# Row scores crossed with column scores, and small ring drains moved off VectorE in cross-attention

## The edit

In a unit with two row scores, one of each parity, the six matmuls are now issued as column (0, 0), column (0, 1), row of parity 0, column (1, 1), row of parity 1, column (1, 0); before, the four column scores came first and the two row scores behind them. The signal to ScalarE stands on the last column score in both. Between the first and last steps of the stage, the maxima, the sums and the turned result are copied out of the ring by ScalarE, behind the exponential of their unit, and the sums are then inverted (a power of -1) and multiplied by GpSimd from SBUF. The output stays with VectorE. Drains are now counted by two semaphores, and a writer waits for the one that belongs to the use three before. The maxima of group 0 ahead of the first batch and the sums, turn and output behind the last one stay with VectorE.

```diff
+def cross_drains():
+
+    kinds = ["scores"] * (XA + 1 + EARLY)
+    for b in range(B):
+        for g in range(G):
+            for kt in range(KT):
+                kinds += [kind for kind, a in cross_ring(g, kt, b == 0, b == B - 1)]
+    counts, drains = [0, 0], []
+    for kind in kinds + ["output"] * 3:
+        i = int(kind in ("maxima", "sums", "turn"))
+        counts[i] += 1
+        drains.append((i, counts[i]))
+    return drains
+
+
+DRAINS = cross_drains()
+
+
+def wait_drained(eng, sems, use):
+    i, count = DRAINS[use]
+    eng.wait_ge(sems[i], count)
+
+
+def vector_drains(uses):
+    return sum(1 for i, count in DRAINS[:uses] if i == 0)
...
-                        pe.wait_ge(drained, use - 2)
+                        wait_drained(pe, both, use - 3)
...
+                def sums(use, r, groups, u):
+
+                    pe.wait_ge(evac, groups)
+                    wait_drained(pe, both, use - 3)
+                    for t in range(TT):
+                        mm = pe.transpose(ring[r][:, t * P:(t + 1) * P], u[:, t * P:(t + 1) * P], ident[:])
+                    mm.then_inc(filled, 1)
+
+                def turn(use, r, groups, sums_use=None):
+                    pe.wait_ge(normed, groups)
+                    if sums_use is not None:
+                        wait_drained(pe, both, sums_use)
+                    wait_drained(pe, both, use - 3)
+                    for t in range(TT):
+                        mm = pe.transpose(ring[r][:, t * P:(t + 1) * P], y[:, t, :], ident[:])
+                    mm.then_inc(filled, 1)
...
+                def columns_wait(b, u, first):
 
                     g, kt = divmod(u, KT)
                     if kt == 0:
                         pe.wait_ge(m_in[g], (b + 1) * 32)
                     if not (first and u < 2):
                         pe.wait_ge(exped, b * UNITS + u - 1)
+
+                def columns_part(u, j, par):
+                    g, kt = divmod(u, KT)
                     m = P if kt < KT - 1 else LAST
+                    rows = slice(HALF * par, HALF * par + KROWS + MP)
+                    return pe.matmul(S[0:m, u % 2, par, j * T:(j + 1) * T],
+                                     kb[g][rows, j, kt * P:kt * P + m], qb[g][rows, j, :],
+                                     start=True, stop=True)
+
+                def scores_columns(b, u, first):
+
+                    columns_wait(b, u, first)
                     for j in range(2):
                         for par in range(2):
-                            rows = slice(HALF * par, HALF * par + KROWS + MP)
-                            mm = pe.matmul(S[0:m, u % 2, par, j * T:(j + 1) * T],
-                                           kb[g][rows, j, kt * P:kt * P + m], qb[g][rows, j, :],
-                                           start=True, stop=True)
+                            mm = columns_part(u, j, par)
                     mm.then_inc(scored, 1)
+
+                def crossed_scores(b, u, first, row_score):
+
+                    columns_wait(b, u, first)
+                    columns_part(u, 0, 0)
+                    columns_part(u, 0, 1)
+                    row_score(0)
+                    columns_part(u, 1, 1)
+                    row_score(1)
+                    columns_part(u, 1, 0).then_inc(scored, 1)
...
+                            crossed = len(rows) == 2 and [cross_banks()[a][3] for a, ahead in rows] == [0, 1]
+                            if crossed:
+                                crossed_scores(b, u, first, row_score)
+                            elif not tail or u == (G - 2) * KT:
+                                scores_columns(b, u, first)
+                            if not crossed:
+                                for n in range(len(rows)):
+                                    row_score(n)
+                            k += len(rows)
...
+                sums(AFTER, AFTER % 3, NG, ub[(G - 1) % 2])
+                turn(AFTER + 1, (AFTER + 1) % 3, NG, AFTER)
+                output(AFTER + 2, (AFTER + 2) % 3, AFTER + 1)
...
+                def copy_out(kind, use, r, g, loads, i):
+
+                    act.wait_ge(filled, use + 1)
+                    if kind == "maxima":
+                        act.wait_ge(m_in[g], loads * 32)
+                        act.copy(mrows[:], ring[r][:].bitcast(BF16)[0:2 * MC, 0:P]).then_inc(copied, 1)
+                    elif kind == "sums":
+                        act.copy(ub[i][:], ring[r][:, 0:T]).then_inc(copied, 1)
+                    else:
+                        act.copy(yT[:].rearrange("p t q -> p (t q)"), ring[r][:, 0:T]).then_inc(copied, 1)
...
+                        for kind, a in cross_ring(g, kt, first, last):
+                            if kind in ("maxima", "sums", "turn"):
+                                copy_out(kind, use + k, (start_bank(first) + k) % 3, g, b + 1, (g - 1) % 2)
+                            k += 1
...
+                def normalise(use, n, g):
+
+                    part = ub[g % 2][:].rearrange("p (q h c) -> p q h c", q=TT, h=4)
+                    wait_drained(pool, both, use)
+                    pool.tensor_tensor(rec[g % 2][:], part[:, :, :, DK], inverse[:], ALU.pow)\
+                        .then_inc(inverted, 1)
+                    pool.wait_ge(inverted, n + 1)
+                    pool.tensor_tensor(
+                        y[:, :, 4 * DK * g:4 * DK * (g + 1)].rearrange("p q (h d) -> p q h d", h=4),
+                        part[:, :, :, 0:DK], rec[g % 2][:].unsqueeze(3).broadcast_to([P, TT, 4, DK]),
+                        ALU.mult).then_inc(normed, 1)
...
+                                if kind == "sums":
+                                    normalise(use + k, b * G + g - 1, (g - 1) % G)
+                                if kind == "scores" and a[0] == XA - 1:
+                                    split(b * G + g + a[1])
...
-                                elif kind == "maxima":
-                                    maxima_out(use + k, r, g, b + 1)
-                                elif kind == "sums":
-                                    pg = (g - 1) % G
-                                    vector_sums(dve, filled, normed, drained, use + k, b * G + g - 1,
-                                                pg, ring[r], rec[pg % 2], y)
-                                elif kind == "turn":
-                                    vector_turn(dve, filled, drained, use + k, a, ring[r], yT)
-                                else:
+                                elif kind == "output":
                                     vector_output(dve, filled, drained, use + k, a, ring[r], x, b - 1)
-                                    done = use + k + 1
+                                    done = vector_drains(use + k + 1)
```

More of the change, by code:

```diff
@@ L1149, in cross_attention_stage @@
         yT = sb("yT", [D, TT, P])
-        (w_in, set_up, filled, drained, maxed, scored, exped, valued, evac, normed, msplit) = sems(
-            nc, ctx, "x_w_in x_set_up x_ring_filled x_ring_drained x_maxed x_scored x_exped x_valued "
-                     "x_evac x_normed x_msplit")
+        inverse = sb("inverse", [P, TT, 4])
+        (w_in, set_up, filled, drained, copied, maxed, scored, exped, valued, evac, inverted, normed,
+         msplit) = sems(
+            nc, ctx, "x_w_in x_set_up x_ring_filled x_ring_drained x_ring_copied x_maxed x_scored x_exped "
+                     "x_valued x_evac x_inverted x_normed x_msplit")
+        both = (drained, copied)
         q_turned, q_copied, q_projected, q_whole = sems(
@@ L1187, in maxima_rows @@
                 def maxima_rows(use, g):
-                    sp.wait_ge(drained, use + 1)
+                    wait_drained(sp, both, use)
                     for par in range(2):
@@ L1251, in turn_maxima, with output @@
                       .then_inc(filled, 1)
+                def sums(use, r, groups, u):
[8 more added lines that the diff above has]
+                        wait_drained(pe, both, sums_use)
+                    wait_drained(pe, both, use - 3)
+                    for t in range(TT):
+                        mm = pe.transpose(ring[r][:, t * P:(t + 1) * P], y[:, t, :], ident[:])
+                    mm.then_inc(filled, 1)
+                def output(use, r, turned):
+                    wait_drained(pe, both, turned)
+                    wait_drained(pe, both, use - 3)
+                    for t in range(TT):
+                        mm = pe.matmul(ring[r][:, t * D:(t + 1) * D], yT[:, t, :], wo[:], start=True, stop=True)
+                    mm.then_inc(filled, 1)
                 def values(n, g, kt, groups, b):
@@ L1279, in _ @@
                     scores_rows(XA + 1 + a, (XA + 1 + a) % 3, 1, a, True)
-                def scores_columns(b, u, first):
+                def columns_wait(b, u, first):
                     g, kt = divmod(u, KT)
@@ L1302, in batch, with row_score @@
                             tail = last and g >= G - 2
```

(54 more changed lines are left out.)

## The computation

```python
    def _L0_xattn_ref(query, key, value, weights, wq, bq, wk, bk, wv, bv, wo, bo):
        ...
        Q = _split_heads(query @ wq + bq)
        K = _split_heads(key @ wk + bk)
        V = _split_heads(value @ wv + bv)
        scores = jnp.einsum('bhqd,bhkd->bhqk', Q, K) / np.sqrt(D_K)
        log_w = jnp.log(weights + 1e-20)[:, None, None, :]
        attn = jax.nn.softmax(scores + log_w, axis=-1)
        out = jnp.einsum('bhqk,bhkd->bhqd', attn, V)
        B, H, S, Dk = out.shape
        out = out.transpose(0, 2, 1, 3).reshape(B, S, D_MODEL)
        return out @ wo + bo
    ...
    x = x + _L0_attn_ref(_layernorm(x, axis=-1), ...)
    x = x + _L0_xattn_ref(_layernorm(x, axis=-1), ctx_1024, ctx_1024, fside_BxS2_0, ...)
    x = x + _L0_ffn_ref(_layernorm(x, axis=-1), ...)
```

## Baseline

| | before |
|---|---|
| median of 3 runs, lowest, highest | 993.56 us, 993.33, 994.91 |
| profiled execution, its time and its span | 993.78 us, 992.0 us |
| busy over the span: PE, DVE, ACT, POOL | 911.9, 805.9, 585.3, 190.7 us |
| busy in 800 to 820 us: PE, DVE, ACT, POOL | 19.50, 1.17, 19.70, 0.81 us |

### Its profile

The page is one execution under the profiler, slowest core; times in us unless marked ns, Lnnn a source line. Parts: engine busy times, 40 slices in busy tenths (PEclk is TensorE's granted clock), DMA queues, the critical chain, the costliest instruction groups (busy, mean ns, idle before and its releaser), DMA issues. The chain is left out here.

```text
span 992.0 us, 22453 instructions
## 1 busy us (share of the span) xinstructions
PE 911.9 (92%) x8720; PEld 453.1 (46%) x8728; DVE 805.9 (81%) x1740; ACT 585.3 (59%) x681; POOL 190.7 (19%) x289
## 2 busy tenths in 40 slices
PE   1848999999789999999999999999999997999998
PEld 1434555565323333333333333333333325888887
DVE  7964777776789999999999999999999914655554
ACT  2414444444126777878878878788788795322221
POOL 8547344445410000000000000000000003200000
PEclk9979999999759999999999999999999996999999
DMA  5371877778674242424242424242424000000000
GB/s 166 117 206 24 242 227 260 253 246 277 146 218 134 42 82 42 83 42 82 43 81 43 82 43 81 43 81 44 77 47 80 4 3 1 1 13 1 11 11 11
DMA packets 60281, 91.37 MB, mean 92 GB/s; under 512 B 8864, under 2 KB 45216, under 8 KB 59800
## 3 DMA queue, kind: packets, MB, share of 16 engines
q1 hardware_dynamic: 60184, 90.04, 35.9%
HBM read 50.46 MB, written 37.98 MB: 89 GB/s over the span
## 5 line engine op out<-in xcount | busy, mean ns | idle before, releaser
L1365 ACT ACTIVATE x_probs<-S 128x1024 f32<-128x1024 f32 (+1 forms) x416 | 423.8, 1026 | 136.2 <-PE S L1292 124.4
L1405 DVE TENSOR_REDUCE x_pmax<-ring 128x1 f32<-128x512 f32 x768 | 476.8, 681 | 15.7 <-PE ring L1235 14.4
L1264 PE MATMUL U<-x_probs,x_v 128*9 128x256 f32 (+1 forms) x3328 | 259.2, 383 | 2.6 <-ACT x_u L1356 0.4
L1235 PE MATMUL ring<-x_k,x_q 51*128 51x512 bf16 x768 | 204.0, 395 | 12.3 <-DVE x_pmax L1405 9.9
L1292 PE MATMUL S<-x_q,x_k 54*128 54x256 bf16 (+1 forms) x1664 | 165.4, 276 | 0.6 <-ACT x_probs L1365 0.4
L1292 PEld LDWEIGHTS S<-x_q,x_k 54*128 54x128 bf16 (+1 forms) x1664 | 48.9, 96 | 160.6 <-issue 114.1
L948 ACT ACTIVATE s_probs<-S 128x1024 f32<-128x1024 f32 x64 | 51.7, 811 | 83.6 <-PE S L878 82.5
L1379 POOL TENSOR_TENSOR x_mparts<-x_nmax,x_zero 128x8 bf16<-128x8 f32 x32 | 6.4, 200 | 491.2 <-DVE x_nmax L1415 491.2
L1235 PEld LDWEIGHTS ring<-x_k,x_q 51*128 51x128 bf16 x768 | 64.0, 94 | 78.3 <-DVE x_pmax L1405 54.5
L1636 ACT ACTIVATE e_silu<-S 128x512 f32<-128x512 f32 x64 | 38.3, 598 | 100.7 <-PE S L1571 100.7
L1264 PEld LDWEIGHTS U<-x_probs,x_v 128*9 128x9 f32 (+1 forms) x3328 | 50.3, 88 | 102.3 <-issue 76.3
(11 more groups left out here) (185 smaller groups left out, 954.7 us busy)
## 6 DMA issues: line engine op xcount, KB each, us to landing
scr_ks<-c_k SPq DMA_DIRECT2D x48, 400.2 KB, 7.4
x_k<-scr_ks SPq DMA_DIRECT2D x64, 300.2 KB
scr_v<-c_v SPq DMA_DIRECT2D x8, 936.0 KB, 8.9
x_v<-scr_v SPq DMA_DIRECT2D x32, 234.0 KB, 4.8
c_ctx<-in_ctxT SPq DMA_DIRECT2D x8, 800.5 KB, 6.4
e_wd<-scr_ks_self SPq DMA_DIRECT2D x8, 384.0 KB, 4.5
scr_qs<-xn SPq DMA_DIRECT2D x48, 64.0 KB, 3.2
x_q<-scr_qs SPq DMA_DIRECT2D x64, 48.0 KB
```

The source lines that it names most:

```text
L1235: pe.matmul(ring[r][:], qb[g][rows, j, qt * P:(qt + 1) * P], kb[g][rows, j, RW * c:RW * (c + 1)], start=True, stop=True)\
L1264: mm = pe.matmul(U[32 * t:32 * t + VW, 0:T], vv[g][0:m, kt, t, :], probs[0:m, (g * KT + kt) % 4, par, j * T:(j + 1) * T], start=(kt == 0), ...
L1365: act.activation(probs[0:m, u % 4, :, :], S[0:m, u % 2, :, :], ACT.Exp)\
L1405: dve.tensor_reduce(pmax[i][:, par, TT * j + qt, c:c + 1], ring[r][:], AX.X, ALU.max).then_inc(drained, 1)
```

## A guess before measuring

Cross-attention was taken as bound by VectorE, busy 194.18 of 200 us. A gain of 28 x 0.63 = 17.6 us, less about 5 us for more missing banks and ScalarE's copies in the last two groups, gave 981 us, range 972 to 992.

## On the chip

The kernel now needs 0.76% more time.

The changed kernel takes 1000.56 us (median of 4 runs, 999.85 to 1002.47) against 993.44 us for the kernel before beside it: ratio 1.0076, 95% interval 1.0058 to 1.0094. The forecast was 981 us; the kernel is 7 us slower.

A forecast was written before the change was run, and what follows sets the result against it.

The forecast's parts named there:

- VectorE is the limit, so 0.63 us less a group makes a group 0.6 us shorter: Cross-attention: copy of maxima, reciprocal and product leave VectorE, 0.63 us a group; it then needs 16.0 us, still above TensorE's 15.
- the 17.6 us of gain: Cross-attention: 0.63 us off VectorE in each of some 28 groups, all taken to be on the path.
- The 15 us a group that I allowed it: TensorE's time for a cross-attention group: about 14.3 us for 13 units with no bank missing, 15 with the small turns.
- The crossing saves TensorE time that is mostly not the limit: Cross-attention units: a row score runs beside a column score of the other half; no size given to the saving.
- The price of the crossing is that the release stands behind both bank waits: Cross-attention units: the last column score, which releases ScalarE, now stands behind both row scores' bank waits.
- the strongest case for a slower kernel: Bank waits hold every exponential back; the loop exceeds 1.28 us a unit by 0.03 over 390 units; about 1005 us; slower 0.09.
- ScalarE gains about 1 us of copies in the last two groups: Last two groups, no row scores left: ScalarE sets the pace and takes on about 1 us of copies.
- GpSimd is nearly idle, so the normalisation is free: Cross-attention: the normalisation moves from VectorE to GpSimd, called nearly idle; no cost was counted for it.

## Review

### Why the prediction was wrong

**The main cause.** The kernel became 7 us slower (1000.56 us for 993.44, ratio 1.0076), in the main for two reasons, and the gain that was to outweigh them isn't there. First, the crossed order puts the column score that releases ScalarE last of six matmuls. Crossing alone, with all drains left on VectorE, took 996.97 us (ratio 1.0031, 1.0018 to 1.0043). In the whole change, with just that column score moved ahead of the second row score, the 25 groups in the middle of cross-attention went from 418.20 back to 415.47 us; before the change they took 415.38. Second, ScalarE drains the ring in the last two groups too, where it sets the pace: 26.75 us for 24.74, and back to 24.74 with those drains alone returned to VectorE. Of the 6.3 us by which the traced span grew when the changed kernel ran again, 3.7 are the first batch and the 25 groups, 2.0 the last two groups, and 0.6 lie behind cross-attention, unexplained.

**"VectorE is the limit, so 0.63 us less a group makes a group 0.6 us shorter": this step failed.** It stood behind the 17.6 us of gain. VectorE's load fell, from 194.18 to 189.04 us in 200, in the kernel that had only the moved drains of the middle groups; it took 994.09 us, ratio 1.0001. The time of a drain doesn't add up on this ring: TensorE issues row scores, small turns and values in one fixed order, and while it works on a small turn VectorE has no row score coming. Of the sums' drain (0.45 us) about half lay in time in which the next row score was still being written. The rest made the next maximum 0.15 us late; two maxima on, by the profile's times, VectorE was ahead of the next row score again (about 520.1 us against 520.17), so the delay reached no issue of TensorE. Taken away, the drains became VectorE's wait: its idle time ahead of the maxima rose from 10.6 to about 21 us in 380, and TensorE's unit starts in the group laid beside stayed within 0.01 us. VectorE does set the pace in some units, those of 1.17 to 1.24 us with two maxima 0.61 us apart; but no small drain stands in them. I had read VectorE's 97% as a limit for the whole group, and passed over TensorE, which was busy for 196.69 us of the same 200; it still was with the drains gone (196.58). The 15 us a group that I allowed it came in no run. TensorE's waits for VectorE are all put down to row maxima (26.1 us in 380 ahead of row scores), none to a sum or a copied maximum, and with the drains moved they stayed at 25.4 us, 80 waits as before. (23 waits of 0.43 us were put down to the transfer of the copied maxima; with the drains moved they were put down to issue, at unchanged times.)

The Trainium skill ("Perfetto Trace Analysis", Identifying the Most-Contended Engine) says to find the bottleneck engine by occupancy and to optimize it first; for VectorE it takes occupancy as a fair measure, for TensorE it calls matmul busy time a poor one. By that rule VectorE at 97% was the engine to relieve, and this case disagrees: 5.1 us less work in 200 moved nothing. The same page's Optimization Strategy goes on to the gaps of that engine and what ends them. The trace agrees with that part: of VectorE's 10.6 us of gaps ahead of the maxima, 9.6 were ended by TensorE's row scores, and the freed time joined these gaps.

**"The crossing saves TensorE time that is mostly not the limit": held.** With the whole change but the release ahead of the second row score, TensorE worked 4.3 us less of 200 than with the drains moved and the scores not crossed (192.33 for 196.58), and the 25 groups took 415.47 us for 415.26. The release was still 0.20 us late there; with crossing and no delay at all nothing was run.

**"The price of the crossing is that the release stands behind both bank waits": named, left out of the forecast, and with the wrong cause.** It was given only as the strongest case for a slower kernel, at 0.03 us a unit and 1005 us, because bank waits would hold every exponential back. The late release is real, but it was 0.008 us a unit (crossing alone added 2.50 us over 325 units), and it needed no missing bank. In units with every bank free, the exponential starts 0.68 us after the unit instead of 0.44, and TensorE's waits for it before the values rose from 17.9 to 86.7 us in 380. With the release moved ahead of the second row score the exponential still starts at 0.64 us, behind the first, which stands on the same half of the partitions. That move gave back 2.73 us over the 25 groups, and not in the two units of a group with long bank waits, which became longer (1.26 and 1.68 us to 1.30 and 1.75). Where a bank was missing, the crossing did save, up to 0.16 us a unit, so the net is small. That this case's 1005 us came near the 1000.56 measured is partly luck: its one term was nearly four times too large, and the 2.0 us of the last two groups aren't in it.

The Trainium skill ("PSUM — Partial Sum Buffer", Engine vs sequencer instructions) says that matmuls start and complete in program order. For the starts the traces disagree: with the release moved ahead, the second row score is issued behind the last column score and yet starts before it (530.27 against 530.38). The two stand on different halves of the partitions. Whether they end in order isn't shown, as the profile's ends of matmuls are modelled.

**"ScalarE gains about 1 us of copies in the last two groups": right in kind, half the size.** 2.0 us were measured. I counted the copies' own time, and the three copies do take 0.99 us together; ScalarE also stands idle ahead of each, 1.15 us together, until TensorE has filled the bank, because its next exponential queues behind the copy.

**"GpSimd is nearly idle, so the normalisation is free": nearly held.** One power of 128 x 8 takes 1.64 us where the reciprocal on VectorE took 0.20, and the turn of the result then waits for it (0.56 us in the batch looked at). It wasn't tried alone. The moved drains together lengthen the 25 groups of a crossed kernel by 0.3 us (418.20 against 417.88) and shorten those of an uncrossed one by 0.1 to 0.2 us (415.26 and 415.17 against 415.38), so nothing points to a large cost.

**What stays open.** The stretch behind cross-attention varied between 170.46 and 171.41 us from kernel to kernel, 0.6 us of the changed kernel's loss, and wasn't followed. The second row score's issue and its bank wait were moved only together; that the gain lies in units with free banks is read from one group. A group takes 16.34 to 17.36 us, 16.6 on the mean, also with the drains moved, in place of the 15 I allowed, and units of 1.43 to 1.75 us at or behind the small uses of the ring take a large part of the difference; another bank or another place for these uses wasn't tried.

### What to carry to other kernels

Before taking work off an engine that is 97% busy, look at what the engine does just behind that work: if it soon waits for its next input anyway, the delay has been absorbed, and the freed time comes back as idle time. Which instruction the other engines wait for is a first hint, but a drain also delays what stands behind it in its queue. When matmuls are reordered for better packing, keep the one that releases another engine's work as early as it was, and look at what it starts behind on its own half of the partitions. Look at each stretch by itself: a drain that costs nothing on ScalarE in the middle costs its copy and its wait where ScalarE sets the pace.

### What was not expected of the hardware

- GpSimd's elementwise power on 128 x 8 float32 took 1635 ns, a subtraction of the same shape on the same engine 202 ns, and the product into 128 x 64 295 ns.
- With banks free, a column score issued ahead of a row score started 0.11 us after it, at the same place of its unit (0.34 us) as when it was issued behind it: what it started behind was the earlier row score on its own half of the partitions.
- The lengths of like groups repeat to 0.02 us from batch to batch (16.34 or 16.35 us for one of the four groups of a batch in the kernel before), so a difference of 0.1 us a group can be read from one trace, while single executions of one kernel spread over 1.6 to 6.6 us. Between the two traces of the changed kernel, whose spans differ by 2.4 us, 2.15 us lie ahead of cross-attention; the first copy of U stands at 311.51 to 314.38 us in the eight traces.
